# A graph attention layer on eight Trainium2 cores: another order of the first loads, the key-sum product on ScalarE, and warm-up products inside the first projection pair

## The chip, the cores and the metric

The kernel runs on the 8 cores of one Trainium2 chip. The batch of 16 graphs is split, 2 graphs on a core, and the cores do not talk to each other. Each core reads its inputs from HBM, works in its own on-chip memory (SBUF, and the PSUM banks that the matmul engine writes) and writes its part of the output. The metric is the device time of the slowest core, in microseconds (us), as the median of several executions. Engines are named as in the profile: PE is TensorE (PEld its weight loads), DVE is VectorE, ACT is ScalarE, POOL is GpSimd, SP is SyncE, which here only issues DMAs.

## What is computed

For each graph of 512 nodes and 384 features: three projections, 12 heads of 32 columns, scores with the adjacency matrix added, a softmax over each row with a rule for rows that are all zero, the output projection, the residual and a layer norm.

```
q, k, v = x @ Wq.T, x @ Wk.T, x @ Wv.T + bv         # each split in 12 heads
a = einsum('bnhd,bmhd->bhnm', q, k) * SCALE + adj[:, None]
pad_mask = all(a == 0, axis=-1)                     # such a row is taken as empty
a = nan_to_num(softmax(where(pad_mask[..., None], -inf, a)))
o = einsum('bhnm,bmhd->bnhd', a, v)
x = layernorm(x + o @ Wo.T + bo)
```

## The kernel before

Everything is computed in pieces of a high and a low part: a float32 value is rounded to the format fp32r (the high part) and the rest is kept as a second fp32r value (the low part). A product of two such values is three matmuls: high by high, high by low, low by high. ACT makes the high parts (`w_high_part`, L684, and `x_high_part`, L688), DVE the low parts of the first three weight pieces and of x (L789, L794), POOL those of the other weight pieces (L371).

The work of a core is a row of 192 steps, one for each unit of (graph, group of 4 heads, half of the queries, head, tile of 128 queries). In a step PE makes the scores of a unit three steps ahead (`scores`, L555 for the first four units, which use `kq_parts` directly, L561 from then on, which reads `kq_stack`, filled by DMAs). DVE adds the adjacency rows and takes the row maximum (`row_max`, L783), ACT the exponential (L692), PE transposes the result (`turn_p`, L572), and DVE or ACT copies it to `pt` (L925, L737). The projections of later head groups and of the second graph (`products`, L478) are cut into pieces and laid between the steps by the table `CHUNKS`. Every engine's program is one list in a fixed order, so an instruction that waits holds back all that stand behind it on its engine, and semaphores order the engines among each other.

**The beginning.** SP issues the loads in the order x tile 0, weight pieces 0, 1, 2 (`load_w`: the keys' and the queries' first 128 columns, then the keys' rest), a tile of the adjacency matrix, pieces 3 and 4, and so on. Tiles 1 and 2 of x are issued by ACT, ahead of its own work (L741). PE first runs 9 products of a zero tile `warm` in bf16 (L625), whose result nobody reads. Then comes the first pair, `first_pair(t)` for the three tiles t of x (L507): six products for each t, keys into `chunk_bank` and queries into `turn_bank` in turn. It needs the high parts of x tile t and of both weight pieces. Behind it PE projects keys 1 (L478, 9 products), makes the linear sums (below), the direct scores of units 0 to 2, and projects queries 1 into `o_bank`.

**The key sums.** A row counts as empty when its maximum is zero and the sum of all its scores is zero as well, and for the sum the kernel multiplies q by the sum of all keys. ACT gets that sum, `k_sum`, for nothing, as the accumulated output of the copy of a key chunk (L706). `k_sum_heads` is that column spread over the four heads, `head_mask` (128 x 4, zeros and ones, made by POOL) times `k_sum`. DVE makes it (L803), behind the low part of the same key chunk (L800), and once PE's `linear_sums` (L518) of the chunk before is done. There are 6 such products, one for each key chunk of the two graphs.

On DVE the order at the beginning is: low parts, then the chunks k 0, q 0, k 1 and the copy of the linear sums (L814), then the row maximum of unit 0, the chunk q 1, and the row maximum of unit 1:

```
            for (kind, index), bank in zip(FIRST_CHUNKS[:4], first_bank):
                chunk(kind, index, 0, bank)
            row_max(0)
            for (kind, index), bank in zip(FIRST_CHUNKS[4:], first_bank[4:]):
                chunk(kind, index, 0, bank)
```

On ACT it is: chunk k 0, high part of weight piece 3, chunk q 0, high part of piece 4, chunk k 1, exponential of unit 0, chunk q 1.

## Time and profile before

| | |
|---|---|
| median of 3 runs | 170.56 us (170.49 to 170.64) |
| the profiled execution's own time | 170.76 us |
| its span on the slowest core, first to last instruction | 169.0 us |
| spans of the 8 cores | 166.2 to 169.0 us |
| PE busy | 156.5 us (93%) |
| DVE busy | 132.9 us (79%) |
| ACT busy | 117.6 us (70%) |
| POOL busy | 51.3 us (30%) |
| chain of waits, share of PE | 85% |

The times of the instructions below are microseconds from the start of the core's span. A row of the timeline gives the start, the duration, the engine, the line of the kernel, the operation, output and inputs, the count of merged instructions, and in brackets how long the engine was idle before it and what ended that. Successive matmuls overlap in such rows, since the end of each is modelled. The distance from one start to the next is the pace. The granted clock of PE is given as a share of the full 2.4 GHz, so 0.50 is 1.2 GHz. Ahead of the first recorded change of the clock it reads 1.00 whatever it was, so there the pace of the products is the measure.

### The profile page before, as it was taken

The page shows a single profiled execution, that of the slowest core. Times are in us where ns is not written, and L with a number is a line of the kernel's source. Part 1 is how long each engine was busy: PE and PEld are TensorE (multiplying, and loading weights), DVE is VectorE, ACT ScalarE, POOL GpSimd, SP SyncE. Part 2 cuts the span into 40 slices and gives each one's busy share as a digit, 9 for nine tenths or more (in the row PEclk, how much of TensorE's full clock was granted, in tenths as well). Part 3 has the DMA queues.
Part 4 walks back from the last instruction along what each step waited for, and adds up shares of the span by engine and source line. Part 5 has one row for each costly group of instructions (what it writes and reads, how often), then busy time and mean ns, then how long its engine had stood idle before and what let it go on. Part 6 is the DMA issues. An engine that isn't in the chain of part 4 may idle for free.

```text
span 169.0 us, 3431 instructions; the slowest of 8 cores (166.2 to 169.0 us)
## 1 busy us (share of the span) xinstructions
PE 156.5 (93%) x1021; PEld 116.0 (69%) x1021; DVE 132.9 (79%) x336; ACT 117.6 (70%) x283; POOL 51.3 (30%) x91
## 2 busy tenths in 40 slices
PE   7289999999899997999999999999999999999960
PEld 2067779998656785755887759985579954967760
DVE  0260669989683999957889789989799997999792
ACT  3252539998996987866989487985859975996200
POOL 2000810000799593100412000870000585551112
PEclk9957999999999999999999999999999999999999
DMA  5896298999089400539808920000870012010022
GB/s 131 242 308 220 62 199 138 189 279 239 20 258 210 95 4 0 118 79 238 254 0 241 211 54 0 0 6 0 197 175 4 0 47 93 8 45 1 4 93 93
DMA packets 10386, 19.23 MB, mean 114 GB/s; under 512 B 1664, under 2 KB 4224, under 8 KB 10368
## 3 DMA queue, kind: packets, MB, share of 16 engines
q1 hardware_dynamic: 10080, 18.49, 43.4%
q10 hardware_dynamic: 288, 0.52, 1.2%
q8 instruction: 9, 0.15, 0.4%
q14 instruction: 9, 0.07, 0.1%
HBM read 8.00 MB, written 1.57 MB: 57 GB/s over the span
## 4 chain that ended last, share of the span: by engine, by line
PE 85%; DVE 4%; DMA 4%; ACT 2%; issue 1%; SPq 0%; POOLq 0%; POOL 0%; DVEq 0%; ACTq 0%
PE turn_bank L572 26%; PE chunk_bank L478 21%; PE o_bank L592 14%; PE score_bank L561 12%; DMA pt<-wq_a 4%; PE score_bank L478 3%; PE turn_bank L507 2%; PE chunk_bank L507 2%; PE chunk_bank L543 2%; PE score_bank L555 2%; DVE p_rows L783 1%; PE o_bank L478 1%; PE chunk_bank L518 1%; DVE k_sum_heads L803 1%; DVE kq_parts L808 1%
## 5 line engine op out<-in xcount | busy, mean ns | idle before, releaser
L692 ACT ACTIVATE p_rows<-p_rows,neg_max 128x512 f32<-128x512 f32 x96 | 68.6, 716 | 12.3 <-DVE neg_max L783 11.9
L783 DVE CUSTOM_DVE_ANT_0 p_rows<-score_bank,adj_rows 128x512 f32<-128x512 f32 x96 | 63.4, 681 | 0.0
L572 PEld LDWEIGHTS turn_bank<-ident,p_rows 128*128 128x128 f32 x384 | 45.9, 141 | 23.0 <-issue 8.3
L572 PE MATMUL turn_bank<-ident,p_rows 128*128 128x128 f32 x384 | 58.9, 275 | 1.1 <-ACT p_rows L692 1.1
L737 ACT ACTIVATE pt<-turn_bank 128x512 f32<-128x512 f32 x50 | 29.6, 593 | 16.9 <-PE turn_bank L572 16.5
L561 PE MATMUL score_bank<-kq_stack 96*128 96x512 f32 x92 | 40.3, 438 | 0.5 <-DVE neg_max L783 0.5
L925 DVE COPY pt<-turn_bank 128x512 f32<-128x512 f32 x46 | 31.7, 689 | 9.3 <-PE turn_bank L572 8.7
L592 PE MATMUL o_bank<-pt,v_rows 128*32 128x512 f32 (+1 forms) x224 | 24.6, 540 | 0.0
L561 PEld LDWEIGHTS score_bank<-kq_stack 96*128 96x128 f32 x92 | 17.4, 189 | 1.8 <-DVE neg_max L783 0.9
L692 ACT ACTIVATION_READ_ACCUMULATOR p_rows<-p_rows,neg_max 128x1 f32 x96 | 18.2, 190 | 0.0
L421 POOL TENSOR_TENSOR ot_lo<-o_cols,ot_hi 128x512 fp32r<-128x512 f32 x3 | 3.9, 1289 | 30.9 <-ACT ot_hi L728 30.9
L478 PE MATMUL chunk_bank<-xt_hi,w_hi 128*128 128x512 f32 x27 | 12.4, 459 | 0.3 <-DVE kq_parts L808 0.3
L421 POOL TENSOR_TENSOR xt_lo<-o_cols,xt_hi 128x512 fp32r<-128x512 f32 (+1 forms) x3 | 3.3, 1105 | 26.3 <-ACT xt_hi L728 26.3
L592 PEld LDWEIGHTS o_bank<-pt,v_rows 128*32 128x32 f32 x224 | 5.3, 108 | 8.6 <-issue 8.1
L478 PE MATMUL chunk_bank<-w_hi,xt_hi 128*128 128x384 f32 x27 | 10.7, 396 | 0.0
L478 PE MATMUL chunk_bank<-xt_hi,w_lo 128*128 128x512 f32 x27 | 10.7, 395 | 0.0
L478 PE MATMUL chunk_bank<-xt_lo,w_hi 128*128 128x512 f32 x27 | 10.6, 393 | 0.0
L800 DVE TENSOR_TENSOR kq_parts<-chunk_bank,kq_parts 128x512 fp32r<-128x512 f32 x6 | 4.1, 690 | 6.7 <-ACT kq_parts L706 6.5
L371 POOL TENSOR_TENSOR w_lo<-pt,w_hi 128x768 fp32r<-128x768 f32 (+1 forms) x2 | 4.5, 2246 | 15.3 <-ACT w_hi L684 15.3
L478 PE MATMUL chunk_bank<-w_lo,xt_hi 128*128 128x384 f32 x27 | 9.1, 337 | 0.0
L478 PE MATMUL chunk_bank<-w_hi,xt_lo 128*128 128x384 f32 x27 | 9.1, 337 | 0.0
L371 POOL TENSOR_TENSOR w_lo<-resid,w_hi 128x1152 fp32r<-128x1152 f32 x1 | 2.7, 2655 | 21.2 <-ACT w_hi L684 21.2
(111 smaller groups left out, 222.1 us busy)
## 6 DMA issues: line engine op xcount, KB each, us to landing
kq_stack<-kq_parts SPq DMA_DIRECT2D x72, 128.0 KB, 2.5
adj_rows<-adj SPq DMA_DIRECT2D x8, 256.0 KB, 5.9
resid<-x SPq DMA_DIRECT2D x2, 768.0 KB, 5.2
out<-resid SPq DMA_DIRECT2D x8, 192.0 KB, 1.9
x_cols<-x_t SPq DMA_DIRECT2D x4, 256.0 KB, 8.4
pt<-wv_a SPq DMA_DIRECT2D x1, 576.0 KB, 10.6
resid<-wo_a SPq DMA_DIRECT2D x1, 576.0 KB, 6.6
x_cols<-x_t ACTq DMA_DIRECT2D x2, 256.0 KB, 5.8
```

The lines of the kernel that those rows point to most:

```text
L371: nc.gpsimd.tensor_tensor(w_lo[:, w, :, cols], w_raw(i), w_hi[:, w, :, cols].bitcast(F32), ALU.subtract).then_inc(w_lo_by_pool, 1)
L421: nc.gpsimd.tensor_tensor(lo[:, g, cols], o_cols[:, cols], hi[:, g, cols].bitcast(F32), ALU.subtract).then_inc(o_lo_ready, 1)
L478: last = pe.matmul(dst, left[i][:, t, left_cols], right[j][:, t, right_cols], start=(t == 0 and i == j), stop=(t == G - 1 and i == 1))
L507: last = pe.matmul(bank[:, :], weight(w)[part][:, t, 0:P], x_part[:, t, :], start=(t == 0 and part == 0 and x_part is xt_hi), stop=(t == G ...
L561: pe.matmul(bank[:, :], q_stack[:, slot, a, rows], k_stack[:, slot, a, :], start=True, stop=True).then_inc(scores_done, 1)
L572: last = pe.transpose(turn_bank[u % TURN_BANKS][:, m * P:(m + 1) * P], p_rows[:, u % SLOTS, m * P:(m + 1) * P], ident[:, :])
L592: last = pe.matmul(o_bank[a * HD:(a + 1) * HD, sum_cols(i)], v_rows[:, m, head:head + HD], keys, start=(m == 0), stop=(m == NT - 1), tile_ ...
L692: nc.scalar.activation(p_rows[:, u % SLOTS, :], p_rows[:, u % SLOTS, :], ACT.Exp, bias=neg_max[:, u:u + 1], scale=-1.0, accum_out=row_sum[ ...
L737: nc.scalar.activation(pt[:, h % PT_SLOTS, a, :, n2 * P:(n2 + 1) * P], turn_bank[u % TURN_BANKS][:, :].rearrange("p (m n) -> p m n", m=NT) ...
L783: nc.vector.tensor_tensor_reduce(p_rows[:, u % SLOTS, :], score_bank[u % SCORE_BANKS][:, :], adj_rows[:, t, :], -1.0, BIG, ALU.add, ALU.mi ...
L800: nc.vector.tensor_tensor(kt_lo[:, slot, :], bank[:, :], kt_hi[:, slot, :].bitcast(F32), ALU.subtract).then_inc(kq_lo_ready, 1)
L925: nc.vector.tensor_copy(pt[:, h % PT_SLOTS, a, :, n2 * P:(n2 + 1) * P], turn_bank[u % TURN_BANKS][:, :].rearrange("p (m n) -> p m n", m=NT ...
```

## The change

Four things change.

1. SP now issues x tiles 1 and 2 itself, behind weight pieces 0 and 1, and weight piece 3 goes ahead of the first adjacency tile. ACT issues no DMA any more.
2. `k_sum_heads` is made by ACT, right behind the copy of the key chunk that gives `k_sum`, as a copy of `head_mask` with `k_sum` as its scale. ACT waits there for its own copy, and for the linear sums of the chunk before. DVE's product is gone.
3. The wait for `head_mask` moves from DVE to ACT.
4. 10 in place of 9 warm-up products at the start, and three more behind each of the first two x tiles' products of the first pair.

```
-WARM_MATMULS = 9
+WARM_MATMULS = 10
+WARM_BETWEEN = [3, 3, 0]
...
             load_x(0, 0)
             load_w(0)
             load_w(1)
+            load_x(0, 1)
+            load_x(0, 2)
             load_w(2)
+            load_w(3)
             load_adj(0, 0)
-            load_w(3)
             load_w(4)
...
+            def keep_warm(count):
+                for _ in range(count):
+                    pe.matmul(o_bank[:, :], warm[:, 0:P], warm[:, :], start=True, stop=True)
+
+            keep_warm(WARM_MATMULS)
...
             for t in range(G):
                 first_pair(t)
+                keep_warm(WARM_BETWEEN[t])
...
                     nc.scalar.activation(kt_hi[:, n % KQ_SLOTS, :], bank[:, :], ACT.Copy, accum_out=k_sum[:, index:index + 1]).then_inc(kq_hi_ready, 1)
+                    act.wait_ge(kq_hi_ready, 2 * n + 1)
+                    wait(act, lin_done, n)
+                    nc.scalar.activation(k_sum_heads[:, :], head_mask[:, :], ACT.Copy, scale=k_sum[:, index:index + 1]).then_inc(k_sum_ready, 1)
...
-            for t in (1, 2):
-                act.dma_start(x_cols[:, t, :], x_t[0, t * P:(t + 1) * P, :]).then_inc(x_loaded[t], 16)
...
-                    wait(dve, lin_done, G * b + index)
-                    nc.vector.tensor_tensor(k_sum_heads[:, :], head_mask[:, :], k_sum[:, index:index + 1].broadcast_to([P, A]),
-                                            ALU.mult).then_inc(k_sum_ready, 1)
```

SP's queue at the start of the program, before (x_cols are the x tiles, pt holds the raw weight pieces):

```order
L277 DMA x_cols<-x_t 128x512
L271 DMA pt<-wk_a 128x384
L271 DMA pt<-wq_a 128x384
L271 DMA pt<-wk_b 128x768
L280 DMA adj_rows<-adj 128x512
L271 DMA pt<-wq_b 128x768
```

and in the changed kernel:

```order
L278 DMA x_cols<-x_t 128x512
L272 DMA pt<-wk_a 128x384
L272 DMA pt<-wq_a 128x384
L278 DMA x_cols<-x_t 128x512 x2
L272 DMA pt<-wk_b 128x768
L272 DMA pt<-wq_b 128x768
L281 DMA adj_rows<-adj 128x512
```

Two loads of x join the queue behind the second weight piece, and the adjacency tile goes behind `wq_b`.

ACT behind the first three high parts of the weights, before:

```order
L706 ACTIVATE kq_parts,k_sum<-chunk_bank 128x512
L684 ACTIVATE w_hi<-pt 128x3x256
L709 ACTIVATE kq_parts<-turn_bank 128x512
L684 ACTIVATE w_hi<-pt 128x1152
L706 ACTIVATE kq_parts,k_sum<-chunk_bank 128x512
L692 ACTIVATE p_rows,row_sum<-p_rows,neg_max 128x512
```

and in the changed kernel:

```order
L713 ACTIVATE kq_parts,k_sum<-chunk_bank 128x512
L716 ACTIVATE k_sum_heads<-head_mask,k_sum 128x4
L691 ACTIVATE w_hi<-pt 128x3x256
L719 ACTIVATE kq_parts<-turn_bank 128x512
L691 ACTIVATE w_hi<-pt 128x1152
L713 ACTIVATE kq_parts,k_sum<-chunk_bank 128x512
L716 ACTIVATE k_sum_heads<-head_mask,k_sum 128x4
L699 ACTIVATE p_rows,row_sum<-p_rows,neg_max 128x512
```

A small copy stands behind each key chunk, ahead of the weight's high part and of the query chunk.

PE at the start of the changed kernel, from the warm-up products to the end of the first x tile's six products and the beginning of the second's:

```order
L629 MATMUL o_bank<-warm 128x512 x10
L510 MATMUL chunk_bank<-xt_hi,w_hi 128x512
L510 MATMUL turn_bank<-xt_hi,w_hi 128x512
L510 MATMUL chunk_bank<-xt_hi,w_lo 128x512
L510 MATMUL turn_bank<-xt_hi,w_lo 128x512
L510 MATMUL chunk_bank<-xt_lo,w_hi 128x512
L510 MATMUL turn_bank<-xt_lo,w_hi 128x512
L629 MATMUL o_bank<-warm 128x512 x3
L510 MATMUL chunk_bank<-xt_hi,w_hi 128x512
```

Before, the second tile's products followed on the sixth product at once. The three warm-up products stand there now, and three more behind the second tile's.

## Rows read from the trace of the kernel before

**Rows 1.** The page's first line.
```profile
span 169.0 us, 3431 instructions; the slowest of 8 cores (166.2 to 169.0 us)
```
**Rows 2.** Timeline of PE, core 0, up to the first direct scores.
```profile
1.18 3.88 PE L625 MATMUL o_bank<-warm 128*128 128x512 bf16 x9 [1.18 <-DVE warm L928]
...
9.26 0.79 PE L507 MATMUL turn_bank<-xt_hi,w_hi 128*128 128x512 f32 x1 [0.54 <-ACT w_hi L684]
...
14.97 0.43 PE L507 MATMUL chunk_bank<-xt_hi,w_lo 128*128 128x512 f32 x1
...
15.69 0.40 PE L507 MATMUL turn_bank<-xt_lo,w_hi 128*128 128x512 f32 x1
...
18.57 1.65 PE L555 MATMUL score_bank<-kq_parts 32*128 32x512 f32 x9
```
**Rows 3.** Timeline of PE, core 2, the same stretch.
```profile
7.93 0.79 PE L507 MATMUL turn_bank<-xt_hi,w_hi 128*128 128x512 f32 x1 [0.30 <-ACT w_hi L684]
...
10.64 0.40 PE L507 MATMUL turn_bank<-xt_hi,w_hi 128*128 128x512 f32 x1
...
15.86 1.65 PE L555 MATMUL score_bank<-kq_parts 32*128 32x512 f32 x9
```
**Rows 4.** The chain that ended last, core 0: its first piece.
```profile
1.64 7.02 DMA pt<-wq_a
```
**Rows 5.** DMA issues of the whole page: size and median us to landing.
```profile
x_cols<-x_t ACTq DMA_DIRECT2D x2, 256.0 KB, 5.8
```
**Rows 6.** Core 0 by stretch: busy times, last granted clock, DMA share, GB/s.
```profile
6.00:8.00 2.00, 0.00 (x0) 0.00 (x0) 0.73 (x2) 0.71 (x2) 0.00 (x0) 1.00 0.94 280
...
12.00:14.00 2.00, 2.00 (x6) 1.61 (x5) 0.00 (x0) 0.00 (x0) 0.00 (x0) 0.50 1.04 312
```
**Rows 7.** Timeline of PE, core 1, two products of the first pair.
```profile
8.68 0.39 PE L507 MATMUL chunk_bank<-xt_hi,w_lo 128*128 128x512 f32 x1
...
9.44 0.63 PE L507 MATMUL chunk_bank<-xt_lo,w_hi 128*128 128x512 f32 x1
```
**Rows 8.** Timeline of ACT and DVE, core 0, ahead of the first direct scores.
```profile
16.48 0.84 ACT L684 ACTIVATE w_hi<-pt 128x768 fp32r<-128x768 f32 x1
...
17.83 0.69 DVE L808 SCALAR_TENSOR_TENSOR kq_parts<-turn_bank,kq_parts 128x512 fp32r<-128x512 f32 x1 [0.39 <-ACT kq_parts L709]
```
**Rows 9.** The costliest groups: busy us, mean ns of one, idle before.
```profile
L692 ACT ACTIVATE p_rows<-p_rows,neg_max 128x512 f32<-128x512 f32 x96 | 68.6, 716 | 12.3 <-DVE neg_max L783 11.9
...
L737 ACT ACTIVATE pt<-turn_bank 128x512 f32<-128x512 f32 x50 | 29.6, 593 | 16.9 <-PE turn_bank L572 16.5
```
**Rows 10.** Timeline of core 0, POOL, DVE and PE behind the direct scores.
```profile
17.47 4.46 POOL L371 TENSOR_TENSOR w_lo<-pt,w_hi 128x768 fp32r<-128x768 f32 x2 [15.34 <-ACT w_hi L684]
...
20.07 1.89 DVE L803 TENSOR_TENSOR k_sum_heads<-head_mask,k_sum 128x4 fp32r<-128x4 f32 x1
...
22.75 0.93 PE L555 MATMUL score_bank<-kq_parts 32*128 32x512 f32 x3 [0.25 <-issue]
...
24.02 0.42 PE L478 MATMUL chunk_bank<-w_hi,xt_hi 128*128 128x384 f32 x1
```
**Rows 11.** Timeline of core 0 at the fourth key chunk, POOL and DVE.
```profile
60.04 3.48 POOL L387 TENSOR_TENSOR resid<-resid,bo_rows 128x1536 f32<-128x1536 f32 x1
...
60.24 0.68 DVE L783 CUSTOM_DVE_ANT_0 p_rows<-score_bank,adj_rows 128x512 f32<-128x512 f32 x1
...
61.66 1.90 DVE L803 TENSOR_TENSOR k_sum_heads<-head_mask,k_sum 128x4 fp32r<-128x4 f32 x1
```
**Rows 12.** Timeline of PE, core 0: its only idle times between 24 and 140 us.
```profile
44.25 0.66 PE L572 MATMUL turn_bank<-ident,p_rows 128*128 128x128 f32 x4 [0.73 <-ACT p_rows L692]
64.22 0.51 PE L561 MATMUL score_bank<-kq_stack 96*128 96x512 f32 x1 [0.51 <-DVE neg_max L783]
65.06 0.66 PE L572 MATMUL turn_bank<-ident,p_rows 128*128 128x128 f32 x4 [0.34 <-ACT p_rows L692]
68.09 0.50 PE L478 MATMUL chunk_bank<-xt_hi,w_hi 128*128 128x512 f32 x1 [0.32 <-DVE kq_parts L808]
```

More of the change, by code:

```diff
@@ L623, in _ @@
             pe.wait_ge(warm_ready, 1)
-            for i in range(WARM_MATMULS):
-                pe.matmul(o_bank[:, :], warm[:, 0:P], warm[:, :], start=True, stop=True)
+            def keep_warm(count):
+                for _ in range(count):
+                    pe.matmul(o_bank[:, :], warm[:, 0:P], warm[:, :], start=True, stop=True)
+            keep_warm(WARM_MATMULS)
             def first_chunk(n):
@@ L747, in _ @@
             w_high_part(2)
+            act.wait_ge(mask_ready, A)
             chunk("k", 0, 0, first_bank[0])
@@ L934, in _ @@
             w_low_part(2)
-            dve.wait_ge(mask_ready, A)
             for (kind, index), bank in zip(FIRST_CHUNKS[:4], first_bank):
```

## The prediction, as it was put on record

> **What bounds the kernel now.** I read the view of all cores first, then each core's timeline of PE, then the page's chain of waits and costliest groups. The slowest core, 0, has a span of 169.0 us and the fastest, 2, one of 166.2 us [rows 1]. The direct scores start at 18.57 us [rows 2] and at 15.86 us [rows 3], so from there to the end it is 150.4 us on one and 150.3 us on the other; worked out in the same way, the other six lie between 150.2 and 150.4 us. So the whole difference between cores arises ahead of the direct scores, and what counts there is the core that gets to them last. Behind them PE is next to gapless: from 24 to 140 us it idles four times, 0.73 us and then 0.51, 0.34 and 0.32 us [rows 12].
>
> What the reader is to see in the beginning: the 9 warm-up products end at 5.06 us, and the second product of the first pair starts only at 9.26 us [rows 2], when `wq_a` has landed at 1.64 + 7.02 = 8.66 us [rows 4] and ACT has rounded it. From there on nothing is waited for, but 13 products take from 9.26 to 14.97 us, 0.44 us each, and the three behind them 0.24 us each [rows 2]. The granted clock is 0.50 in between [rows 6], which is 1.2 GHz. Core 2 rises to 2.4 GHz at 10.64 us, 2.7 us after its second product [rows 3]; core 0 needs 5.7 us.
>
> **The change, part by part.** The profiled execution took 170.76 us, 0.20 above the median of 170.56, so the sum is made from it and 0.20 taken off at the end. About 0.2% (0.3 us) is what a measurement of this kernel can tell from no change.
>
> *Loads.* The two x tiles on ACT's queue, 524 KB together, land in 5.8 us (median) [rows 5], so they travel beside x tile 0, `wk_a` and `wq_a` and take a share of the same bandwidth. Now they stand behind `wq_a`. At the 280 GB/s of the stretch from 6 to 8 us [rows 6] they are worth 524 / 280 = 1.9 us, and the second product starts at 9.26 - 1.9 = 7.4 us. Bounds: 0 (one queue moves no more of its own bytes than it did) and 2.2. The x tiles themselves come later, but six products and three warm-up ones, 9 x 0.43 = 3.9 us, stand ahead of their use. Weight piece 3 ahead of the adjacency tile costs nothing: SP only issues, and the first adjacency tile is first read behind the direct scores.
>
> *Products.* Before, the last product of the pair starts 16 products after the second one, at 15.69 us [rows 2]. With six warm-up products between them it is 22. From the second product to the rise of the clock it is 2.7 us on core 2 and 5.7 us on core 0. The core that comes last decides, so I take 5.3, near the later value: 5.3 / 0.43 = 12.3 products, and 9.7 x 0.23 = 2.2 us for the others. The last one starts at 7.4 + 5.3 + 2.2 = 14.9 us. **-0.8 us.** Bounds: rise after 2.7 us, 7.4 + 2.7 + 15.7 x 0.23 = 13.7 us (-2.0); never in this stretch, 7.4 + 22 x 0.43 = 16.9 us (+1.2). The tenth warm-up product is over at about 5.5 us, ahead of any data, and costs nothing; without that cover it would be 0.43 us. The six between are not covered by any wait in this account: they cost 1.4 us at the fast pace and 2.6 us at the slow one.
>
> *The small product on ACT.* The direct scores start right behind DVE's low part of the queries, 17.83 + 0.69 = 18.52 us [rows 8], which waits for ACT: key copy, high part of weight piece 3, query copy. A 128x4 copy with a wait for ACT's own result now stands in this row. The trace has none like it. The nearest row is the difference of an exponential with two operands from memory, 716 ns, and a plain copy, 593 ns [rows 9], 0.12 us, and that is the lower end; the upper end is a whole 128x512 copy, 0.59. I take 0.3, nearer to the lower, since the copy has 4 columns. PE's own work (the second key chunk and the linear sums) ends at about 18.5 us as well, so nothing hides it. **+0.3 us.** ScalarE: Activation LUTs of the Trainium skill, in its section on what ACT_TABLE_LOAD costs, puts an ACTIVATE at 186 ns plus 0.833 ns a column, 93 ns more for each operand that is a column in memory, an estimate of 0.28 us here; by it the sum would be the same within 0.02 us, and no row before shows it. The same copy stands between a key copy and an exponential at 41 us, ahead of the idle of 0.73 us that ends with ACT [rows 12]: **+0.3 us**, bounds 0 and 0.59. At the later key chunks PE does not wait for ACT.
>
> *The product that DVE loses.* Two of the six k_sum_heads products took 1.89 and 1.90 us instead of some 0.15. The first runs from 20.07 to 21.96 us while POOL is busy from 17.47 to 21.93 us [rows 10], the other from 61.66 to 63.56 us, with POOL from 60.04 to 63.52 us [rows 11]. Both end with POOL's instruction. DVE stood still behind them. Without the first, the row maximum of unit 0 starts 1.8 us earlier, at about 20.2 us, and its exponential is over by about 21.7 us, before PE needs either. PE now loses 0.25 us of idle time at 22.75 us [rows 10], with the 0.16 us by which a product's row (0.39) is longer than its pace (0.23) 0.41 us; and from there to the first value chunk it needs 1.27 us for three products and four transposes, 3 x 0.23 + 0.4 = 1.1 us of work, so it waits another 0.2: **-0.6 us**, bounds 0 and -1.0. Without the second, the three idle times of PE that follow it, 0.51 + 0.34 + 0.32 = 1.17 us [rows 12], have no cause left: **-1.0 us**, some 0.2 kept back for ACT's copy in the same place; bounds -0.5 and -1.2. What is late next in both places is PE itself. Of the other four, 0.15 us each lies beside PE's work.
>
> SBUF — State Buffer of the Trainium skill, section SBUF: two separate sides, says that DVE, when both its inputs lie in SBUF, and GpSimd lock a shared pair of ports against each other for a whole instruction and that ScalarE has ports of its own. By that rule, which the two rows bear out, moving the product to ACT removes the stall and does not just move it.
>
> Sum: -0.8 + 0.3 + 0.3 - 0.6 - 1.0 = -1.8 us. 170.76 - 1.8 - 0.2 = **168.8 us**.
>
> **The rivals.**
> *A. The clock stays up.* Core 1 was already fast when its third product ran (0.39 us at 8.68 us) and slow again at 9.44 us (0.63 us) [rows 7]; the warm-up products had raised the clock, and the thin work afterwards let it drop. With data 1.9 us earlier and work without a hole, it may hold on every core. Then the last product starts at 7.4 + 22 x 0.23 = 12.5 us, 3.2 us earlier, and the time is 170.56 - 3.2 - 1.0 = 166.4 us. Against it: core 0 still has a hole of 1.9 us between the warm-up products and the second product, the maximum over eight cores counts, and some cores, core 2 among them, never rose ahead of the pair. 0.15. TensorE: Matmul & The Clock Gate of the Trainium skill, section "What's actually happening", lets the clock fall after idleness. By that rule alone this rival would be likelier, but core 1 fell with products of the first pair running.
>
> *B. The loads gain nothing.* If one queue moves no more bytes than it did beside ACT's, the second product stays at 9.26 us, and the last one starts at 9.26 + 5.3 + 2.2 = 16.8 us, +1.1: 170.56 + 1.1 - 1.0 = 170.7 us, no change. For it: nothing in the trace shows a queue alone in the first 6 us. Against: later on SP's queue alone moves 312 GB/s [rows 6]. 0.09.
>
> *C. Slower.* The warm-up products between the tiles run at 1.2 GHz on the core that comes last, because the clock does not rise until the pair is over, and the data are late as in B: 9.26 + 22 x 0.43 = 18.7 us, +3.0 us, and the time is 172.6 us. It decides from the point where the last product starts over 1.3 us later than before (17.0 us), as the other terms give back 1.0 us. 0.07.
>
> *D. The stall only changes its instruction.* DVE's next instruction, the row maximum, would wait for POOL in its place, and the 1.6 us stay: 170.4 us, no change. Against it: a row maximum ran in 0.68 us at 60.24 us, in the middle of POOL's instruction [rows 11]. 0.04.
>
> **How the numbers follow.** Forecast 0.65, A 0.15, B 0.09, C 0.07, D 0.04. The time is that of the forecast, 168.8 us. Its own bounds in the beginning (-2.0 and +1.2) seldom fall together with the others': 167.4 to 170.0 us. The range takes in part of A below and half of B and D above: 167.2 to 170.4 us. Faster by over 0.2%: the forecast and A, with a little of B and D, 0.83. Within 0.2%: the rest of B and D, 0.09. Slower: C and the upper tail of B, 0.08.
>
> **What would show it.** `wq_a` lands at about 6.8 us on the slowest core, and the last product of the first pair starts at 14.9 us there. The granted clock reads 0.50 or the pace 0.43 us for some 12 products, warm-up ones among them. No DVE instruction lasts beside POOL's weight piece, and the row maximum of unit 0 starts 1.6 us behind the start of the direct scores, not 3.4 us. PE idles about 1.0 us at the exponential near 42 us and not near 62 us. From the direct scores to the end it is 149.1 us in place of 150.4 us. The forecast is wrong if that stretch is not at least 1 us shorter, or if the direct scores start later than 19 us on the slowest core.

## The result and the profile after

The changed kernel takes 169.86 us (median of 20 executions), the kernel before 170.64 us in the executions beside them. The ratio is 0.990, with an interval of 0.987 to 0.993, which is 1.7 us and agrees with the 168.8 us of the forecast. Seven of the 20 executions of the changed kernel, from 171.0 us up and the profiled one (173.24 us, span 171.3 us) among them, lie more than 1.5% above its fastest and are left out of the ratio but not of the two medians, which are therefore only 0.8 us apart. The kernel was profiled once more (after_again below, 0.988, interval 0.984 to 0.993), and the rows of this section are from there. First line of the page:

```profile
span 166.7 us, 3450 instructions; the slowest of 8 cores (163.5 to 166.7 us)
```

Before it was 169.0 us, and 166.2 to 169.0 us [rows 1]. Timeline of PE on the slowest core, 6, as in [rows 2]:

```profile
1.18 4.45 PE L629 MATMUL o_bank<-warm 128*128 128x512 bf16 x10 [1.18 <-DVE warm L934]
...
7.68 0.50 PE L510 MATMUL turn_bank<-xt_hi,w_hi 128*128 128x512 f32 x1 [1.72 <-ACT w_hi L691]
...
9.09 1.46 PE L629 MATMUL o_bank<-warm 128*128 128x512 bf16 x3
...
12.76 0.82 PE L629 MATMUL o_bank<-warm 128*128 128x512 bf16 x3
...
14.57 0.40 PE L510 MATMUL turn_bank<-xt_lo,w_hi 128*128 128x512 f32 x1
...
17.84 1.66 PE L558 MATMUL score_bank<-kq_parts 32*128 32x512 f32 x9
```

The second product starts at 7.68 us in place of 9.26, the last one of the pair at 14.57 in place of 15.69, the direct scores at 17.84 in place of 18.57. From there to the end it is 148.9 us, where it was 150.4. The stretches of the same core (as in [rows 6]) show why the 22 steps from the second product to the last take 6.9 us and not 22 x 0.23 = 5.1:

```profile
6.00:8.00 2.00, 0.32 (x1) 0.30 (x2) 0.34 (x1) 0.52 (x1) 0.00 (x0) 1.00 0.95 201
8.00:10.00 2.00, 2.00 (x9) 0.84 (x7) 0.76 (x2) 1.15 (x2) 0.00 (x0) 0.79 1.00 348
10.00:12.00 2.00, 2.00 (x6) 1.58 (x5) 1.63 (x3) 0.84 (x1) 0.00 (x0) 0.50 0.94 334
12.00:14.00 2.00, 2.00 (x9) 1.24 (x8) 0.09 (x1) 0.00 (x0) 0.00 (x0) 0.86 1.02 333
```

On this core the clock came up at 5.7 us, when the warm-up products were just over, fell to 0.50 at 9.1 us with products running, 1.5 us behind the idle time of 1.72 us that ends at 7.68 us, and was back at 12.6 us. Three of the eight cores (0, 5 and 6) fell so, and they are the three slowest. ACT and DVE on core 6 ahead of and behind the direct scores, and POOL beside them (as in [rows 8, 10]):

```profile
15.32 0.19 ACT L713 ACTIVATION_READ_ACCUMULATOR kq_parts<-chunk_bank 128x1 f32 x1
15.55 0.30 ACT L716 ACTIVATE k_sum_heads<-head_mask,k_sum 128x4 fp32r<-128x4 f32 x1
15.75 0.83 ACT L691 ACTIVATE w_hi<-pt 128x768 fp32r<-128x768 f32 x1
16.49 0.57 ACT L719 ACTIVATE kq_parts<-turn_bank 128x512 fp32r<-128x512 f32 x1
```
```profile
17.10 0.69 DVE L814 SCALAR_TENSOR_TENSOR kq_parts<-turn_bank,kq_parts 128x512 fp32r<-128x512 f32 x1 [0.86 <-ACT kq_parts L719]
18.73 0.69 DVE L809 TENSOR_TENSOR kq_parts<-chunk_bank,kq_parts 128x512 fp32r<-128x512 f32 x1 [0.94 <-ACT kq_parts L713]
19.33 0.16 DVE L820 COPY lin<-turn_bank 128x16 f32<-128x16 f32 x1
19.41 0.68 DVE L792 CUSTOM_DVE_ANT_0 p_rows<-score_bank,adj_rows 128x512 f32<-128x512 f32 x1
```
```profile
16.74 4.45 POOL L374 TENSOR_TENSOR w_lo<-pt,w_hi 128x768 fp32r<-128x768 f32 x2 [14.60 <-ACT w_hi L691]
...
59.30 3.51 POOL L390 TENSOR_TENSOR resid<-resid,bo_rows 128x1536 f32<-128x1536 f32 x1
```

The small product takes 0.30 us and waits for the end of ACT's read of the sum. POOL's work lasts as long as before, but nothing of DVE's stretches beside it: the row maximum of unit 0 starts 1.57 us behind the direct scores, in place of about 3.4. At the fourth key chunk DVE's row maxima keep their 0.69 us inside POOL's 3.51 (first row below), and of PE's four idle times of [rows 12] one is left, longer than before (second row):

```profile
61.51 0.69 DVE L792 CUSTOM_DVE_ANT_0 p_rows<-score_bank,adj_rows 128x512 f32<-128x512 f32 x1
```
```profile
43.50 0.66 PE L575 MATMUL turn_bank<-ident,p_rows 128*128 128x128 f32 x4 [1.06 <-ACT p_rows L699]
```

### The profile page after: what moved, and what is told of

It is laid out like the page before. It is cut to its first block, busy times and chain, and to the rows that moved or that the text cites. A ratio compares the mean times of both kernels' runs of the same rounds, so it can differ in the third digit from the quotient of the medians.

```text
span 171.3 us, 3450 instructions; the slowest of 8 cores (163.5 to 171.3 us)
## 1 busy us (share of the span) xinstructions
PE 159.3 (93%) x1028; PEld 117.7 (69%) x1028; DVE 129.4 (76%) x330; ACT 120.2 (70%) x289; POOL 51.2 (30%) x91
## 3 DMA queue, kind: packets, MB, share of 16 engines
HBM read 8.00 MB, written 1.57 MB: 56 GB/s over the span
## 4 chain that ended last, share of the span: by engine, by line
PE 75%; SPq 9%; DMA 8%; DVE 2%; ACT 2%; issue 1%; POOLq 0%; POOL 0%; DVEq 0%; ACTq 0%
PE turn_bank L575 23%; PE chunk_bank L481 17%; PE o_bank L595 14%; PE score_bank L564 11%; SPq L310 6%; DMA kq_stack<-kq_parts 5%; DMA pt<-wq_a 3%; PE score_bank L481 3%; PE turn_bank L510 2%; PE chunk_bank L546 2%; SPq L272 1%; PE chunk_bank L510 1%; SPq L278 1%; PE o_bank L629 1%; PE chunk_bank L521 1%
## 5 line engine op out<-in xcount | busy, mean ns | idle before, releaser
L575 PEld LDWEIGHTS turn_bank<-ident,p_rows 128*128 128x128 f32 x384 | 47.1, 143 | 21.9 <-issue 8.0
L575 PE MATMUL turn_bank<-ident,p_rows 128*128 128x128 f32 x384 | 60.2, 280 | 0.0
L564 PE MATMUL score_bank<-kq_stack 96*128 96x512 f32 x92 | 41.0, 446 | 3.2 <-DMA kq_stack<-kq_parts 3.2
L481 PE MATMUL chunk_bank<-xt_hi,w_hi 128*128 128x512 f32 x27 | 13.0, 480 | 0.1
L481 PE MATMUL chunk_bank<-xt_hi,w_lo 128*128 128x512 f32 x27 | 10.9, 403 | 0.0
L374 POOL TENSOR_TENSOR w_lo<-pt,w_hi 128x768 fp32r<-128x768 f32 (+1 forms) x2 | 4.4, 2240 | 14.3 <-ACT w_hi L691 14.3
L792 DVE DVE_READ_ACCUMULATOR2_ANT neg_max<- 128x1 f32 x96 | 7.9, 83 | 0.0
```

The costliest lines, as they stand in the source:

```text
L374: nc.gpsimd.tensor_tensor(w_lo[:, w, :, cols], w_raw(i), w_hi[:, w, :, cols].bitcast(F32), ALU.subtract).then_inc(w_lo_by_pool, 1)
L481: last = pe.matmul(dst, left[i][:, t, left_cols], right[j][:, t, right_cols], start=(t == 0 and i == j), stop=(t == G - 1 and i == 1))
L564: pe.matmul(bank[:, :], q_stack[:, slot, a, rows], k_stack[:, slot, a, :], start=True, stop=True).then_inc(scores_done, 1)
L575: last = pe.transpose(turn_bank[u % TURN_BANKS][:, m * P:(m + 1) * P], p_rows[:, u % SLOTS, m * P:(m + 1) * P], ident[:, :])
L792: nc.vector.tensor_tensor_reduce(p_rows[:, u % SLOTS, :], score_bank[u % SCORE_BANKS][:, :], adj_rows[:, t, :], -1.0, BIG, ALU.add, ALU.mi ...
```

## The experiments

Three distances are read in every profile, on each core: T, the start of the last product of the first pair; S, the start of the direct scores; and E, from S to the end. The table gives the median of the executions that the ratio counts, the ratio with its interval, and the mean span of all cores in these executions against the kernel before on the same chip. That mean is less moved by the one core that comes last. S-T and E are those of most cores. Cores that come early have some longer ones.

| kernel | us | ratio | mean of cores | S-T | E |
|---|---|---|---|---|---|
| order_only | 169.31 | 0.993 (0.990 to 0.995) | -1.5 | 2.9 | 150.3 |
| mask_only | 171.18 | 1.004 (1.002 to 1.007) | +0.2 | 3.3 | 148.8 to 151.9 |
| before_between | 172.08 | 1.007 (1.005 to 1.009) | +1.2 | 2.9 | 150.3 |
| after_dve_mask | 169.66 | 0.994 (0.992 to 0.996) | -1.4 | 2.9 | 150.2 |
| after_no_between | 168.13 | 0.982 (0.978 to 0.987) | -3.5 | 3.3 | 149.0 |
| after_again | 169.01 | 0.988 (0.984 to 0.993) | -2.6 | 3.3 | 148.8 (one core 150.4) |
| after_late_x | 168.58 | 0.987 (0.985 to 0.990) | -2.5 | 3.3 | 148.8 |
| late_x_no_between | 168.40 | 0.986 (0.984 to 0.988) | -3.3 | 3.3 | 148.9 (two cores 149.7 and 150.3) |
| mask_q_first | 169.38 | 0.991 (0.989 to 0.993) | -1.6 | 2.7 | 149.1 |
| q_copy_first | 166.74 | 0.976 (0.974 to 0.978) | -3.8 | 2.7 to 4.0 | 149.0 |
| warm_14 | 166.21 | 0.977 (0.974 to 0.980) | -3.8 | 2.7 to 3.7 | 149.0 |

Where a range stands in the last two rows, the pair was over so early that PE then waited for DVE's low part of weight piece 2; on the cores that come last S-T is 2.7.

**1. The loads alone (order_only).** The kernel before, with SP's new order and nothing else:

```
+            load_x(0, 1)
+            load_x(0, 2)
             load_w(2)
+            load_w(3)
             load_adj(0, 0)
-            load_w(3)
...
-            for t in (1, 2):
-                act.dma_start(x_cols[:, t, :], x_t[0, t * P:(t + 1) * P, :]).then_inc(x_loaded[t], 16)
```

> The kernel before, with only the first transfers in the new order on SP's queue, 9 warm-up products and none between. Theory (loads): wq_a lands at 6 to 7 us on every core in place of 7.3 to 9.5, the last product of the pair starts about 1.9 us earlier or more, as no warm-up product stands between, and from the direct scores to the end it stays 150.3 to 150.4 us: 168.0 to 168.8 us. Rival (the warm-up products are what pays): the clock falls in the pair on most cores, the direct scores start at most 0.8 us earlier on the slowest core, and the time is 169.8 us or more.

The chain that ended last, on its slowest core, 4 (as in [rows 4]):

```profile
1.64 5.48 DMA pt<-wq_a
7.72 0.80 PE turn_bank L509
```

`wq_a` lands at 7.12 us in place of 8.66, and the second product starts 1.5 us earlier. E stays 150.3 us on the slower cores. This part alone is worth 1.3 us. It took 169.3 us where 168.0 to 168.8 was expected: on cores 4 and 6 the clock came up only at 12.9 and 13.7 us, and T is 14.0 to 14.3 us there.

**2. The small product alone (mask_only).** The kernel before, with ACT's product in place of DVE's:

```
+                    act.wait_ge(kq_hi_ready, 2 * n + 1)
+                    wait(act, lin_done, n)
+                    nc.scalar.activation(k_sum_heads[:, :], head_mask[:, :], ACT.Copy, scale=k_sum[:, index:index + 1]).then_inc(k_sum_ready, 1)
...
-                    wait(dve, lin_done, G * b + index)
-                    nc.vector.tensor_tensor(k_sum_heads[:, :], head_mask[:, :], k_sum[:, index:index + 1].broadcast_to([P, A]),
-                                            ALU.mult).then_inc(k_sum_ready, 1)
...
```

> The kernel before, with only the product of mask and key sum moved from DVE to ACT. Theory (stall removed): no DVE instruction lasts beside POOL, the direct scores start 0.2 to 0.3 us later for the same last product of the first pair, and from there to the end it is 148.8 to 149.1 us in place of 150.4, so the time is 169.3 to 169.6 us. Rival (the DMA wait takes its place): PE, 0.6 us earlier behind the direct scores, meets the stack transfers of the second group before they have landed, idles 1 to 3 us there on some cores, and the time is 170.5 to 172 us.

Slower. The rival had the time, 170.5 to 172 us, but not the cause: no core waits for kq_stack in this profile. On cores 0, 1, 4 and 5 E is 148.8 to 149.1 us, so the stalls are gone. On the other four it is 150.4 to 151.9 us, and there the clock fell behind the direct scores. PE of core 3, then its stretches:

```profile
17.09 0.58 PE L518 MATMUL turn_bank<-k_sum_heads,kq_parts 128*128 128x4 f32 x4 [0.21 <-ACT kq_parts L712]
```
```profile
18.00:20.00 2.00, 2.00 (x12) 1.45 (x12) 1.38 (x4) 0.88 (x4) 2.00 (x2) 1.00 0.47 107
20.00:22.00 2.00, 2.00 (x7) 1.58 (x6) 0.00 (x0) 0.82 (x2) 1.07 (x1) 0.57 0.87 195
22.00:24.00 2.00, 2.00 (x5) 0.83 (x4) 0.61 (x1) 0.60 (x1) 0.00 (x0) 0.50 0.98 219
```

PE is busy for 2.00 of 2.00 us while the clock reads 0.57 and 0.50. What stands ahead of that is a wait for ACT's query copy, four 4-column products, and scores that use 32 rows.

**3. The product on ACT without the longer wait (mask_q_first).** mask_only, and on ACT the query copy ahead of the weight piece:

```
-            w_high_part(3)
             chunk("q", 0, 0, first_bank[1])
+            w_high_part(3)
```

> The kernel before with the small product on ACT (as in mask_only) and the query copy ahead of the high part of weight piece 3 on ACT. Theory 'the wait ahead of the linear sums lets the clock fall': mask_only lost to a clock that fell right behind the direct scores on four cores, where PE had stood still for 0.5 us and then run linear sums and 32-row products. With the query copy early that wait is gone: direct scores 2.7 us behind the last product of the first pair in place of 3.28, no fall of the clock between 18 and 28 us on any core, 149.0 us from there to the end on all eight, time 169.0 us, ratio about 0.990. Rival 'the clock falls by the products, not by the wait': two cores or more still fall behind the direct scores and lie over 150 us from the end there, time 170.3 us or more.

S-T is 2.7 us, no core falls behind the direct scores, and E is 149.0 to 149.2 us on all eight. Core 3 again:

```profile
20.00:22.00 2.00, 2.00 (x10) 1.15 (x9) 0.42 (x1) 1.03 (x3) 1.17 (x1) 1.00 0.94 210
22.00:24.00 2.00, 2.00 (x15) 2.00 (x14) 2.00 (x6) 1.08 (x3) 0.00 (x0) 1.00 0.92 205
```

With the wait the time is 0.4% above the kernel before, without it 0.9% below. Over all profiles, the clock fell to 0.50 between 14 and 30 us on 7 of the 48 cores of the six profiles with an S-T of 3.3 us (both of the changed kernel among them), and on none of the 64 of the other kernels, the one before among them. The longer wait is not all of it. Where the clock had come up only at 13 us or later, it fell again on 4 of 8 cores with that wait and on none of 11 without it, and six of those eight cores are of mask_only, where the data come late. This is part of why four of the seven falls are in mask_only, and one at most in each profile with the new loads. In q_copy_first, core 2 waited 0.96 us at another place (keys 1, 12.16 us) with its clock up since 4.7 us, and did not fall. That the longer wait brings the falls in mask_only rests on this experiment's edit, on one profile of each kernel and on the times. What else it takes is open.

**4. The warm-up products between the tiles, alone (before_between).**

```
-WARM_MATMULS = 9
+WARM_MATMULS = 10
+WARM_BETWEEN = [3, 3, 0]
```

> The kernel before with ten warm-up products at the start and the six inside the first pair, nothing else. With the old order of the loads the second product of the pair starts at 8 to 9.3 us. Theory 'dead weight': the six only lengthen the pair, by 1.4 us where the clock is up and by up to 2.6 us where it is at 1.2 GHz; the last product of the pair starts at 15.5 to 17.5 us on the slowest core, the rest is unchanged (150.3 us behind the direct scores), and the time is 171.2 to 172.5 us, slower than before. Rival 'denser work raises the clock earlier': the clock is up for more of the pair than before, the last product starts at 15.5 us or earlier on every core and the time is 170.5 us or less.

Slower, as expected. On the slowest core, 7, T is 17.24 us, 1.55 us later than the latest one before. Rival C of the prediction is this mechanism. On the changed kernel it did not come true, since the data were early. PE there, one group at each of the two paces:

```profile
11.86 1.50 PE L627 MATMUL o_bank<-warm 128*128 128x512 bf16 x3
...
15.42 0.82 PE L627 MATMUL o_bank<-warm 128*128 128x512 bf16 x3
```

**5. The changed kernel with the product on DVE (after_dve_mask).**

```
-                    act.wait_ge(kq_hi_ready, 2 * n + 1)
-                    wait(act, lin_done, n)
-                    nc.scalar.activation(k_sum_heads[:, :], head_mask[:, :], ACT.Copy, scale=k_sum[:, index:index + 1]).then_inc(k_sum_ready, 1)
...
+                    wait(dve, lin_done, G * b + index)
+                    nc.vector.tensor_tensor(k_sum_heads[:, :], head_mask[:, :], k_sum[:, index:index + 1].broadcast_to([P, A]),
+                                            ALU.mult).then_inc(k_sum_ready, 1)
...
```

> The changed kernel with the small product back on DVE: the order of the loads and the warm-up products alone. Theory 'ACT's product pays twice': the direct scores start 2.88 us behind the last product of the first pair in place of 3.28, and from there to the end it is 150.3 us in place of 148.8, so 1.1 us slower than the changed kernel where the stack transfers are in time. Since these start at the same distance from the direct scores, but their reader comes 0.6 to 1.0 us later, PE waits for kq_stack at about 40 us less than in the changed kernel, under 1 us, and the clock does not fall there. Rival 'the transfers are late by themselves': the wait at 40 us is over 1.5 us on three cores or more, as in the changed kernel, with a fall of the clock behind it, and the end lies over 152 us behind the direct scores there.

As expected: S-T 2.9, E 150.1 to 151.2 us, no wait for kq_stack, and the longest such product on DVE takes 1.90 to 1.93 us again, on every core. In the mean of the cores the move to ACT is worth 2.6 - 1.4 = 1.2 us here, where the prediction's last four terms give 1.0. By the ratios it is 0.7 to 1.0 us.

**6. The changed kernel without the six (after_no_between).**

```
-WARM_BETWEEN = [3, 3, 0]
+WARM_BETWEEN = [0, 0, 0]
```

> The changed kernel without the six warm-up products between the x tiles. Theory (they are dead weight): the second product starts at about 7 us, x tile 1 has its high part by 8 to 9 us, so PE waits at most 0.5 us for it, and the direct scores start 0.9 to 1.4 us earlier on cores that run fast and up to 2.6 us earlier on slow ones; the time is 167.0 to 167.8 us in runs without a wait at 40 us. Rival (they hold the clock up): with holes of about 1 us ahead of x tiles 1 and 2 the clock falls on more cores than in the changed kernel (one to three of eight), the direct scores start later than 18 us on some core in most runs, and the time is 169 us or more.

Faster than the changed kernel by 0.6 to 0.8% of the ratio, though the intervals touch, and 168.1 us is above the expected 167.0 to 167.8. T is 10.9 to 12.6 us, and seven of the eight cores of the profile kept the clock through the pair without the six. Only three executions (166.40, 168.13 and 168.33 us) stand behind this ratio. The other three took 170.04, 186.50 and 189.94 us, two of them with cores at a mean clock of 0.80 to 0.84 (last section). But late_x_no_between below points the same way in the mean of the cores.

**7. Late x tiles (after_late_x) and the kernel again (after_again).** The first profile of the changed kernel (the execution of 173.24 us) showed a wait that the prediction did not have. PE and SP's queue on core 3:

```profile
43.03 0.76 PE L564 MATMUL score_bank<-kq_stack 96*128 96x512 f32 x1 [3.24 <-DMA kq_stack<-kq_parts]
```
```profile
25.28 2.08 SPq L272 DMA_DIRECT2D resid<-wo_a  x1
27.40 0.43 SPq L290 DMA_DIRECT2D bo_rows<-bo  x1
27.87 1.92 SPq L278 DMA_DIRECT2D x_cols<-x_t  x3
29.83 10.77 SPq L310 DMA_DIRECT2D kq_stack<-kq_parts  x12
```

In after_late_x, `bo` and the x tiles of the second graph go behind the stack transfers of group 1:

```
-                load_bias(bo_rows, bo, bo_loaded)
-                for t in range(G):
-                    load_x(1, t)
+            def load_later():
+                load_bias(bo_rows, bo, bo_loaded)
+                for t in range(G):
+                    load_x(1, t)
...
             load_rest()
             stack(0, 1)
+            load_later()
```

> The changed kernel, with the output bias and the three x tiles of the second graph loaded behind the second group's stack transfers instead of ahead of them. Theory (queue): in the changed kernel PE stands still for 0.7 to 3.2 us at about 38 to 43 us on five of eight cores, because those transfers share the DMA engines with 960 KB that nobody needs before about 44 us, and two to three cores then lose more to the slow clock. Then no core idles there for a DMA, every core takes 148.8 us from the direct scores to the end, and the time is 166.5 to 168 us. Rival (the transfers are late because each of the twelve is slow to issue and land whatever goes beside it): the idle time stays within 0.5 us of what it was and the time stays at 168.6 us, with some runs at 171.

> The changed kernel itself, on another chip and beside the others. Theory 'the queue': the transfers of kq_stack for group 1 begin 10.3 us or more behind the direct scores on every core, because bo and the three x tiles of the second graph stand ahead of them; PE waits for them at step 13 (38 to 43 us) by 0.5 us or more on at least two cores, and only there are the direct scores followed by more than 149.5 us, unless the clock fell behind the direct scores. Rival 'only the disturbed profile showed it': in an undisturbed profile no core waits there and all lie at 148.8 us. Time 169.0 us, ratio to before 0.990.

after_late_x had E at 148.7 to 148.9 us on all eight cores and no wait for the stack, which looked like proof. Its time, 168.6 us, was that of the rival, and the unchanged kernel in after_again had no such wait either, though its transfers began 10.3 to 12.4 us behind the direct scores. Of the two profiles of this kernel only the first has the wait, and the theory falls as an account of the time: the two ratios, 0.987 and 0.988, are one within their intervals. In that first profile the wait did cost more than itself. On cores 0, 3, 4 and 6, which waited for 1.75 to 3.24 us, the clock read 0.50 from about 40 to 42 us on and E is 151.1 to 153.8 us. Core 5 waited for 0.67 us, its clock stayed up, and E is 148.8 us. In the other profiles all that is shown is that the queue has little slack there: order_only waits for 0.34 and 0.18 us on two cores, mask_q_first for 0.48 and 0.47 us on two, after_no_between for 0.41 to 0.79 us on four.

**8. Both edits (late_x_no_between), and the query copy first (q_copy_first).** The second kernel has the edit of experiment 3 besides.

> The changed kernel without the six warm-up products inside the first pair, and with bo and the three x tiles of the second graph loaded behind the transfers of kq_stack for group 1. Theory 'two separate costs': the six products only push the work behind them back (0.9 to 1.4 us), and the x tiles ahead of the stack transfers only cost where these come late. Then both gains add: direct scores at 14.4 to 15.8 us as without the six, 148.8 us from there to the end on all eight cores as with the late x tiles, slowest span about 164.6 us, time about 166.3 us. Rival 'the clock needs the six': without them the clock is at 1.2 GHz during the pair on some core, the last product of the pair starts past 14 us there and the time is over 168 us. Rival 'the stack transfers come late anyway': PE waits 0.4 us or more for kq_stack at about 38 us on some core.

> The kernel late_x_no_between, and on ACT the copy of the first query chunk goes ahead of the high part of weight piece 3 (0.84 us). Theory 'ACT's row sets the direct scores': the direct scores start 3.28 us behind the last product of the first pair because ACT's key copy, small product, weight piece and query copy stand in a row ahead of DVE's low part. Without the weight piece in it the low part ends 0.8 us earlier, and PE's own work (nine products of 0.23 us and the linear sums) is the bound: 2.5 to 2.7 us in place of 3.28, time 0.6 us less than late_x_no_between. Rival 'the weight piece is needed': POOL's low part of piece 3 begins 0.6 us later and PE waits for it at the projection of queries 1, about 2 us behind the direct scores, or DVE and ACT are late with unit 0; then from the direct scores to the end it is 149.4 us or more and the time stays within 0.3 us.

late_x_no_between gave 168.4 us, not 166.3: four cores fell to 1.2 GHz inside the pair, and T was 14.70 us on core 7. Against after_late_x the mean of the cores gains 0.8 us, the slowest core nearly nothing, so the six are a cost on average and do not decide on the core that falls. With the query copy first, 166.7 us. ACT on its slowest core, 6, and PE's first direct scores there:

```profile
14.31 0.30 ACT L719 ACTIVATE k_sum_heads<-head_mask,k_sum 128x4 fp32r<-128x4 f32 x1
14.51 0.58 ACT L722 ACTIVATE kq_parts<-turn_bank 128x512 fp32r<-128x512 f32 x1
14.99 2.12 ACT L694 ACTIVATE w_hi<-pt 128x768 fp32r<-128x768 f32 x2
```
```profile
16.02 1.66 PE L561 MATMUL score_bank<-kq_parts 32*128 32x512 f32 x9
...
17.86 0.50 PE L484 MATMUL o_bank<-xt_hi,w_hi 128*128 128x512 f32 x1 [0.19 <-POOL w_lo L377]
```

S-T is 2.7 us, 0.57 less. The later weight piece costs 0.19 us at queries 1. In the mean of the cores the edit gives 0.5 us. The rest of the 1.7 us is on the core that comes last: in all six executions of late_x_no_between its mean clock was 0.974 to 0.977, in those of q_copy_first no core's was under 0.979, and no T was over 13.4 us in the profile. The edit does nothing ahead of T, so whether it caused this is open.

**9. More warm-up products at the start (warm_14, warm_18).** q_copy_first with `WARM_MATMULS = 14` and `18`, in place of 10.

> The kernel q_copy_first with 18 warm-up products at the start in place of 10. In q_copy_first four cores had the clock up at 4.5 to 5.0 us, stood still for 1.5 to 2.4 us ahead of the second product of the pair, and fell to 1.2 GHz at 7.9 to 8.5 us for 3.4 us; these are the slowest four. Theory 'the gap ahead of the second product drops the clock': with PE busy until 6.5 to 7.8 us the clock stays up on at least seven cores, the last product of the pair starts at 12.3 us or earlier, the slowest span is 164.0 us or less, time about 165.9 us. Rival 'thin work drops it anyway': three cores or more still fall between 7 and 12 us, the eight products only delay the pair where the data come early, and the time is 166.7 us or more.

> The kernel q_copy_first with 14 warm-up products at the start, between its 10 and the 18 of warm_18. In the profile of warm_18 no core had the clock at 1.2 GHz between the warm-up products and the end of the pair, but four cores ran at 0.81 of full speed from 12.2 us to the end, and seven of eight executions took 187 us; the eighth took 166.6. Theory 'the gap ahead of the second product drops the clock to 1.2 GHz': with the gap about 1 us shorter than in q_copy_first at most two cores fall between 7 and 12 us, the slowest span is 164.2 us, and an execution without the level of 0.81 takes 166.2 us. Theory 'work without a break in the beginning brings the level of 0.81': some executions, fewer than the seven of eight, take 185 us or more. Rival 'that level came by chance of the chip': none of the executions takes over 170 us.

In neither profile did a core fall to 1.2 GHz, and T was 12 us or less everywhere. In q_copy_first four cores fell. But warm_14 gains nothing that can be told from q_copy_first (0.977 and 0.976). Its last core reaches the direct scores at 14.91 us in place of 16.02, but on cores 5 and 7 PE now waits for 1.15 and 0.85 us behind them, and E is 150.0 and 149.8 us. On core 5 ACT had stood still for the next weight piece, which holds back all that is behind it there:

```profile
16.56 1.17 ACT L694 ACTIVATE w_hi<-pt 128x1152 fp32r<-128x1152 f32 x1 [2.25 <-DMA pt<-wv_a]
```

And seven of the eight executions of warm_18 took 186.8 to 187.8 us (the eighth 166.57). Of its 8 cores, four or two stood at 185 us with a mean clock of 0.83, the rest at 164. The level, 0.81, came at 12.2 to 12.5 us in the profile and went at 172.6 to 174.1 us, 11 to 12 us ahead of the end (the expectation above has it last to the end). The stretches of core 4:

```profile
12.00:18.00 6.00, 5.61 (x25) 4.61 (x26) 2.69 (x6) 3.92 (x9) 3.31 (x2) 0.82 0.98 240
18.00:30.00 12.00, 12.00 (x64) 10.38 (x63) 8.49 (x22) 7.40 (x18) 1.16 (x1) 0.81 1.00 239
...
60.00:100.00 40.00, 40.00 (x231) 29.72 (x229) 30.76 (x79) 29.63 (x76) 10.11 (x17) 0.81 0.44 107
```

So q_copy_first is the version to keep: 2.4% faster than the kernel before and some 1.3% faster than the changed one by the ratios, with five of five executions between 166.45 and 166.84 us.

## Why the prediction was right, and where it was not

*Bound.* Right for the kernel before. In the changed kernel E is 148.7 to 148.9 us on seven cores of after_again, but 150.4 us on core 3, whose clock fell at 18.05 us, behind the direct scores. That a core can lose there again was not in the forecast. The last core to reach the direct scores still set the time.

*Loads, -1.9 us at the second product.* It came at 7.68 us, forecast 7.4, and `wq_a` landed at 7.09 us, forecast 6.8. So it was 1.6 us. order_only shows it alone. Rival B is out.

*Products, -0.8 us at the last one.* 14.57 us against 14.9, so -1.1 us. The size was nearly right, the mechanism in part, and that the two agree is luck: the forecast let the clock rise once, 5.3 us behind the second product, and core 6 had it at 0.50 only from 9.1 to 12.6 us. In the trace it rises at 4.0 to 7.2 us on seven cores, during the warm-up products or up to 1.5 us behind them. It stays up through the pair on four (1, 3, 4 and 7: rival A, core by core), and falls and returns on three. The kernel before had this already: on cores 0, 1, 3 and 7 the clock came up at 4.3 to 5.6 us and fell at 7.7 to 9.1 us, so core 0 did not need 5.7 us for a first rise, as the prediction has it, but had its clock up once before and lost it. Rival A failed as a forecast of the time only because the slowest core counts. The step that names the six warm-up products uncovered was right: alone they cost 1.2 us in the mean of the cores (forecast 1.4 at the fast pace). With the new loads and DVE's product they cost 0.15 us, with ACT's product 0.8 or 0.9. This difference is not explained.

*The small product, +0.3 us twice.* The copy takes 0.30 us, but S-T grew by 0.40, since it also waits for the end of the read of the sum. The idle time near 43 us grew from 0.73 to 1.06 us, as forecast. ScalarE: Activation LUTs of the Trainium skill gave an estimate of 0.28 us by its section on what ACT_TABLE_LOAD costs, and the trace agrees. What the forecast did not see is that those 0.4 us at the direct scores can cost the clock too, which made mask_only slower.

*The stalls, -0.6 and -1.0 us.* Together with the idle time at 43 us E was to shrink by 1.3 us and shrank by 1.6: the second stall gave back its whole 1.17 us, the first about 0.8. Rival D is out, by the row maximum of 0.69 us beside POOL's instruction. SBUF — State Buffer of the Trainium skill, section SBUF: two separate sides, has ScalarE on ports of its own, and this agrees.

*The sum.* On the slowest cores of the two profiles the terms measured -1.1, +0.4, +0.3, -0.8 and -1.2 us, together -2.3, the difference of the spans (169.0 and 166.7 us), where the sum has -1.8. The fourth is what is left of E. The ratio gives -1.7, so part of the close agreement is luck. The parts do not add up when each is tried alone: -1.5, +0.2 and +1.2 us in the mean of the cores give -0.1, and all together gave -2.6. Of this gap of 2.5 us, 1.4 is the product on ACT, which gave 1.2 us with the new loads and lost 0.2 alone, where the clock fell behind the direct scores, and 1.0 is the six, which cost 1.2 us alone and 0.15 with the new loads.

One number ahead of the prediction is wrong: a core's work is a row of 96 steps, not 192. Nothing was worked out from it.

## What to carry to other kernels

Where all cores must finish, read each core: a part can help in the mean and leave the slowest core where it was, and it is the clock's history on that core that decides. When a small operation moves to another engine, look at the whole row ahead of the reader. Here the move alone cost 0.4% of the time, and with the query copy put ahead of a weight piece that was not yet needed it gained 0.9%. And a wait seen in one execution has to be seen again before it is built upon.

## What the hardware did that was not expected

- The clock fell to 1.2 GHz with PE busy all the time (core 3 of mask_only, 20 to 24 us). TensorE: Matmul & The Clock Gate of the Trainium skill, section "What's actually happening", lets it fall after idleness. The idle time in front of it was 0.21 us by the row, or 0.36 us by the starts of the products (0.59 us from the last one of keys 1 to the linear sums, in place of 0.23), at 17 us, and PE then ran with no more than 0.06 us between two rows until the clock fell at 20.3 us.
- A third level, 0.81, stayed for nearly all of the rest of the program once it had come (12.3 to 172.6 us on core 4 of warm_18, whose span is 185.0 us). It was seen in 7 of 8 executions of warm_18, 2 of 6 of after_no_between, 1 of 6 of warm_14 and of before_between, 1 of 26 of the changed kernel, and in none of the 52 of the kernel before whose clocks were listed. These kernels have more warm-up products, or a clock that stays up longer in the beginning, but q_copy_first has that too and never showed it in five executions, so the cause is not settled. The same page, in the section "Seeing it yourself", tells of a current limit at 13/16 for a whole die as soon as three cores of it do dense matmuls. The level agrees. The extent does not: in three executions of warm_18, in the one of warm_14 and in one of after_no_between only two cores of one die had it, and as a rule all eight cores of this kernel run dense matmuls without it.
- The issue of `wo_a` on SP's queue took 0.57 to 0.61 us on 106 of the 112 cores profiled, 1.4 to 2.0 us on five, and 2.08 us on core 3 above. What held it is open.
